# One tanh and one product over both feature halves of the GRU candidate, in place of two each

## The chip, the cores and the metric

One core of one Trainium2 chip. The metric is device time in microseconds of one execution. An execution profiled by the hardware gives the trace; three other runs give the times.

## What is computed

Two layers. The first is a cross attention over two keys (one constant, one made from a condition vector), which comes down to a sigmoid of score differences and is added to x. The second is a gated recurrent unit (GRU) over 64 time steps with batch 64 and 256 features, conditioned on the same vector, its outputs added to x again. The change touches the GRU alone. Cut to that:

```python
def step(h, xs):
    xzt, xrt, xht = xs
    z = jax.nn.sigmoid(xzt + h @ U_z + vz)
    r = jax.nn.sigmoid(xrt + h @ U_r + vr)
    hh = jnp.tanh(xht + r * h @ U + vh)
    h_new = (1.0 - z) * h + z * hh
    return (h_new, h_new)
_, out_t = jax.lax.scan(step, h0, xs)      # 64 steps, h: 64 x 256
```

x is 64 x 64 x 256 (batch, time, feature), float32.

## The kernel before

All engines run programs written by hand, with semaphores between them; nothing reorders them. Features stand on the 128 partitions in two halves (KC = 2, index m for an output half, k for an input half), the batch of 64 in the columns. So a gate's state is a tile of 128 x 2 x 64, and its halves lie in two neighbouring PSUM banks: z in banks 2 and 3, the candidate c in 4 and 5, r in 6 and 7.

The first part (to about 55 us) loads weights and x, turns x, does the attention and leaves x1 in `xT`. GpSimd splits the weights into parts of lower precision. Then come the 64 steps of the GRU in 16 groups of GS = 4 steps, v = 0 to 3. A loop body of two groups is run 7 times; group 0 and group 15 (`last`) are written apart. A gate's bank holds four steps' columns twice (`par`). ScalarE `seed`s them with the condition's term (L528), TensorE adds the projections of x (`project`, 12 matmuls of 128 x 256 per gate and group), and then each step adds h @ U in its own 64 columns (`recur`).

Precision is kept by splitting: h stands as two float16 parts, `h16[0]` (L705) and the remainder `h16[1]` (L709), U as two or three parts, and `rh` = r * h the same. `recur` multiplies parts 0 first, then the remainders. Its matmuls all have line 370 (`add`), as have the projections; the names in the trace tell them apart (`ps<-h,u`, `ps<-rh,u`, `ps<-x_hi,w_hi` and so on).

One step on the engines:

- TensorE (PE): r and z from h, 32 matmuls. `r_pre[m]` and `z_pre[m]` are signalled when a half is complete. Then a transpose of an output y (L427), at v = 1 to 3 a few candidate projections for the next group (`WHILE_RH`), and 20 candidate matmuls from `rh`, which signal `c_pre[0]` and, four matmuls later, `c_pre[1]`. Then the projections of `WHILE_H` that fill the time until the next h is there: 8 of r at v = 0; at v = 1 four of r, one of z, three of c; at v = 2 five of z, three of c; at v = 3 six of z. The c projections of v = 1 and 2 wait for the tanh that reads the same bank (`c_ready`). Then the next step's `recur` from h. The last group has no projections.
- ScalarE (ACT): sigmoid of r for each half (L554), sigmoid of z over both halves in one (L559, the scale read from the tile `unscale`), at v = 3 the seed of r, then tanh for each half (L570, a constant scale). Behind it stand at v = 0 the seed of z, at v = 3 the seed of c, at odd v a copy of the transposed outputs (L542), and at v = 0 the rounding of x1 (L507).
- VectorE (DVE): `rh` and its parts, `keep` = (z - 1) * h (L722), `zc` = z * c for each half (L726), then `in_parts` (L704, L705, L709) makes h = zc - keep and its parts in the order: part 0 of half 0, whole h, part 0 of half 1, the two remainders. Then y = h + x1 (L739), and at v = 0 two subtractions for `x_lo` (L659), one ahead of `keep`, one behind y.

`in_parts` waits per half:

```python
for k in range(KC):
    dve.wait_ge(a_ready[k], a_count)
    if k == KC - 1:
        nc.vector.tensor_tensor(whole, a[:], b, op).then_inc(whole_ready, 1)
    nc.vector.tensor_tensor(parts[0][:, k], a[:, k], b[:, k], op).then_inc(parts_ready[0][k], 1)
```

The very last step (group 15, v = 3) makes only whole h (L731), y, a transpose and the last output copy and store.

Of the kernel before, what the change touches and what calls it, by code (L numbers as in the profile page):

```python
# [36 lines left out]
ALU = mybir.AluOpType  # L37
# [11 lines left out]
H_SCALE = 2.0 ** 10  # L49
# [7 lines left out]
def build(nc, x, condT_vectors, consts, W_qT, W_kv, W_proj, W_z, U_z, C_z, W_r, U_r, C_r, W, U, C_, out):  # L57
# [8 lines left out]
    with ExitStack() as ctx:  # L66
# [96 lines left out]
        c_pre = [sem(f"c_pre{k}") for k in range(KC)]  # L163
        r_ready = [sem(f"r_ready{k}") for k in range(KC)]
        z_ready = sem("z_ready")
        c_ready = [sem(f"c_ready{k}") for k in range(KC)]
        rh_ready = sem("rh_ready")
        rh16_ready = [[sem(f"rh16_{n}_ready{k}") for k in range(KC)] for n in range(2)]
        x_used = sem("x_used")
# [4 lines left out]
        x_lo_ready = sem("x_lo_ready")  # L174
        split = sem("split")
        w_split = sem("w_split")
        zc_ready = [sem(f"zc_ready{k}") for k in range(KC)]
        y_ready = sem("y_ready")
        yT_ready = sem("yT_ready")
        o_ready = sem("o_ready")  # L180
# [80 lines left out]
        def _(pe):  # L261
# [146 lines left out]
            def group(grp, par, first=False, last=False):  # L408
                for v in range(GS):
                    one_more = value(pe, GS * grp + v + 1)  # L410
                    if not (first and v == 0):
                        recur(R, par, v, 0, (0,), h16, h16_ready, one_more)
                        if v == 1 and not last:
                            pe.wait_ge(seeded[Z], grp + 2)
                        recur(Z, par, v, 0, (0,), h16, h16_ready, one_more)
                        recur(R, par, v, 0, (1,), h16, h16_ready, one_more)
                        recur(R, par, v, 1, (0, 1), h16, h16_ready, one_more, r_pre)
                        recur(Z, par, v, 0, (1,), h16, h16_ready, one_more)
                        recur(Z, par, v, 1, (0, 1), h16, h16_ready, one_more, z_pre)

                    if not (first and v < 2):
                        pair = 2 * grp + v // 2 - 1
                        if v % 2 == 0:
                            pe.wait_ge(y_ready, 2 * pair + 2)
                            if not first:
                                pe.wait_ge(o_ready, pair)
                        i = nc.tensor.transpose(ps[:, YT_BANK, (v % 2) * P:(v % 2 + 1) * P],  # L427
                                                y[:, (v // 2 + 1) % 2, v % 2].rearrange("p t b -> p (t b)"), ident)
                        if v % 2:
                            i.then_inc(yT_ready, 1)  # L430
                    if WHILE_RH[v] and not last:
                        project(C, WHILE_RH[v], 1 - par)
                    if not (first and v == 0):
                        if v == 0:
                            pe.wait_ge(seeded[C], grp + 2)
                        recur(C, par, v, 0, (0,), rh16, rh16_ready, one_more)
                        recur(C, par, v, 0, (1,), rh16, rh16_ready, one_more)
                        recur(C, par, v, 1, (0, 1), rh16, rh16_ready, one_more, c_pre)
                    if not last:
                        if v == GS - 1:  # L440
                            pe.wait_ge(seeded[R], grp + 3)
                        for g, which in WHILE_H[v]:
                            if v == 0:
                                pe.wait_ge(x_hi_ready, KC * (grp + 2))
                            if v == 1 and g == R:
                                pe.wait_ge(x_lo_ready, KC * (grp + 2))
                            if g == Z:
                                pe.wait_ge(z_ready, one_more)
                            if g == C:
                                pe.wait_ge(c_ready[max(m for m, k, n in passes(g, which))], one_more)  # L450
                            i = project(g, which, 1 - par)
                        if v == GS - 1:
                            i.then_inc(x_used, 1)
# [22 lines left out]
        def _(act):  # L476
# [68 lines left out]
            def group(grp, par, first=False, last=False):  # L545
                for v in range(GS):
                    one_more = value(act, GS * grp + v + 1)
                    if v == 0 and not (first or last):
                        act.wait_ge(x_used, grp)
                        round_x1(grp + 1, 1 - par, 0)  # L550
                    if not (first and v == 0):
                        for m in range(KC):
                            act.wait_ge(r_pre[m], one_more)
                            nc.scalar.activation(r_g[:, m], gate(R, m, par, v), ACT.Sigmoid,  # L554
                                                 scale=1 / H_SCALE).then_inc(r_ready[m], 1)
                    if v == 0 and not (first or last):
                        round_x1(grp + 1, 1 - par, 1)
                    act.wait_ge(z_pre[KC - 1], one_more)
                    nc.scalar.activation(z_g[:], gate_both(Z, par, v), ACT.Sigmoid,  # L559
                                         scale=unscale[:, 0:1]).then_inc(z_ready, 1)  # L560
                    if first and v == 0:
                        act.wait_ge(x1_ready, 4 * SLICES)
                        for slots in range(2):
                            seed(R, slots)
                    if v == GS - 1 and not last:
                        act.wait_ge(r_ready[KC - 1], one_more)
                        seed(R, par)
                    for m in range(KC):
                        act.wait_ge(c_pre[m], one_more)
                        nc.scalar.activation(c_g[:, m], gate(C, m, par, v), ACT.Tanh,  # L570
                                             scale=1 / H_SCALE).then_inc(c_ready[m], 1)
                    if v == 0 and not last:
                        seed(Z, 1 - par)
                    if v == GS - 1 and not last:
                        act.wait_ge(c_ready[KC - 1], one_more)
                        seed(C, par)
                    if v % 2 and not (first and v < 2):
                        copy_pair(2 * grp + v // 2 - 1)
# [6 lines left out]
        def _(dve):  # L585
# [126 lines left out]
            def group(grp, par, first=False, last=False):  # L712
                for v in range(GS):
                    t = GS * grp + v
                    one_more, two_more = value(dve, t + 1), value(dve, t + 2)
                    now, prev = hs[:, v % 2], hs[:, (v + 1) % 2]
                    if not (first and v == 0):
                        in_parts(rh[:], r_g, prev, ALU.mult, r_ready, one_more, rh_ready, rh16, rh16_ready, one_more)
                    if v == 0 and not (first or last):
                        rest_of_x1(grp + 1, 1 - par, 0)  # L720
                    dve.wait_ge(z_ready, one_more)
                    nc.vector.scalar_tensor_tensor(out=keep[:], in0=z_g[:], scalar=1.0, in1=prev,  # L722
                                                   op0=ALU.subtract, op1=ALU.mult)
                    for k in range(KC):
                        dve.wait_ge(c_ready[k], one_more)
                        nc.vector.scalar_tensor_tensor(out=zc[:, k], in0=z_g[:, k], scalar=H_SCALE, in1=c_g[:, k],  # L726
                                                       op0=ALU.mult, op1=ALU.mult).then_inc(zc_ready[k], 1)
                    if last and v == GS - 1:
                        for k in range(KC):
                            dve.wait_ge(zc_ready[k], one_more)  # L730
                        nc.vector.tensor_tensor(now, zc[:], keep[:], ALU.subtract).then_inc(hs_ready, 1)  # L731
                        dve.wait_ge(hs_ready, two_more)
                    else:
                        in_parts(now, zc, keep[:], ALU.subtract, zc_ready, one_more,
                                 hs_ready, h16, h16_ready, two_more)
                    slot = v // 2
                    if v % 2 == 0 and not first:
                        dve.wait_ge(yT_ready, 2 * grp + slot - 1)
                    nc.vector.scalar_tensor_tensor(  # L739
                        out=y[:, slot, :, v % 2], in0=now, scalar=1 / H_SCALE,  # L740
                        in1=xT[:, :, bass.ds(t, 1), :].rearrange("p k t b -> p k (t b)"),
                        op0=ALU.mult, op1=ALU.add).then_inc(y_ready, 1)
                    if v == 0 and not (first or last):
                        rest_of_x1(grp + 1, 1 - par, 1)
# [74 lines left out]
```

## Time and profile before

| what | value |
|---|---|
| three runs, us | 272.81, 277.58, 279.74 |
| median of them, us | 277.58 |
| profiled execution, first to last instruction (span), us | 268.9 |
| profiled execution's own time | not recorded apart from its span |
| granted TensorE clock, mean | 0.990 |
| PE busy, share of the span | 252.9 us, 94% |
| DVE busy | 193.2 us, 72% |
| ACT busy | 131.5 us, 49% |
| POOL busy | 23.1 us, 9% |

The span runs from the first to the last instruction of the profiled execution; a run's time holds what lies around it too. Busy is the sum of an engine's instructions. Matmuls are pipelined and their ends are modelled, so a short stop between two of them can lie inside the record of the first. In the timeline a row gives start and duration in us, engine, line, operation, output<-inputs, shape and count; several instructions of a kind in a row are merged, and "[0.73 <-DVE h L705]" is idle time ahead of them and what ended it. The time axis starts with the first instruction.

### The profile page before, as it was taken

The page shows a single profiled execution, that of the slowest core. Times are in us where ns is not written, and L with a number is a line of the kernel's source. Part 1 is how long each engine was busy: PE and PEld are TensorE (multiplying, and loading weights), DVE is VectorE, ACT ScalarE, POOL GpSimd, SP SyncE. Part 2 cuts the span into 40 slices and gives each one's busy share as a digit, 9 for nine tenths or more (in the row PEclk, how much of TensorE's full clock was granted, in tenths as well). Part 3 has the DMA queues.
Part 4 walks back from the last instruction along what each step waited for, and adds up shares of the span by engine and source line. Part 5 has one row for each costly group of instructions (what it writes and reads, how often), then busy time and mean ns, then how long its engine had stood idle before and what let it go on. Part 6 is the DMA issues. An engine that isn't in the chain of part 4 may idle for free.

```text
span 268.9 us, 11140 instructions
## 1 busy us (share of the span) xinstructions
PE 252.9 (94%) x4358; PEld 233.3 (87%) x4358; DVE 193.2 (72%) x977; ACT 131.5 (49%) x487; POOL 23.1 (9%) x27
## 2 busy tenths in 40 slices
PE   8899999999999999999999999999999999999760
PEld 4899999999898989898999999898989898989640
DVE  2438746755787888878787878787887878787760
ACT  1048244463646463746464555646463746464330
POOL 0019994000000000000000000000000000000000
PEclk9999999999999999999999999999999999999995
DMA  7999650000000100000000000000000000000001
GB/s 215 256 251 203 141 93 2 0 4 0 2 28 22 30 18 27 18 24 19 19 19 19 19 19 21 19 25 18 25 18 27 18 24 19 19 19 19 22 24 38
DMA packets 12223, 12.16 MB, mean 45 GB/s; under 512 B 432, under 2 KB 12208, under 8 KB 12208
## 3 DMA queue, kind: packets, MB, share of 16 engines
q1 hardware_dynamic: 11664, 11.42, 17.8%
q10 hardware_dynamic: 544, 0.52, 0.6%
q8 instruction: 11, 0.18, 0.3%
q14 instruction: 4, 0.03, 0.1%
HBM read 7.75 MB, written 4.19 MB: 44 GB/s over the span
## 4 chain that ended last, share of the span: by engine, by line
PE 85%; DVE 5%; ACT 3%; issue 2%; DMA 2%; SPq 1%; DVEq 0%; ACTq 0%
PE ps L370 68%; PE ps L361 5%; PE ps L345 3%; PE ps L427 2%; PE ps L320 2%; DMA w_cond<-in_L_cond_C 2%; DVE rh L705 2%; ACT r_g L554 2%; PE ps L290 1%; PE ps L281 1%; PE ps L303 1%; ACT nproj L488 1%; DVE xT L652 1%; PE ps L298 1%; DVE w1m L638 1%
## 5 line engine op out<-in xcount | busy, mean ns | idle before, releaser
L370 PE MATMUL ps<-h,u 128*128 128x64 f16 x2016 | 71.2, 193 | 2.2 <-DVE h L705 2.2
L370 PEld LDWEIGHTS ps<-h,u 128*128 128x128 bf16 x2016 | 63.8, 98 | 6.4 <-DVE h L705 2.5
L370 PE MATMUL ps<-rh,u 128*128 128x64 f16 x1260 | 58.8, 194 | 2.8 <-DVE rh L705 2.6
L370 PEld LDWEIGHTS ps<-rh,u 128*128 128x128 bf16 x1260 | 46.2, 98 | 13.6 <-issue 5.0
L370 PE MATMUL ps<-x_hi,w_lo 128*128 128x256 f32 x192 | 52.3, 294 | 0.0
L370 PE MATMUL ps<-x_hi,w_hi 128*128 128x256 f32 x192 | 51.6, 301 | 0.0
L554 ACT ACTIVATE r_g<-ps 128x64 f32<-128x64 f32 x126 | 21.5, 222 | 59.0 <-PE ps L370 57.3
L705 DVE TENSOR_TENSOR rh<-r_g,hs 128x64 f16<-128x64 f32 x126 | 28.0, 222 | 23.1 <-ACT r_g L554 22.3
L370 PE MATMUL ps<-x_lo,w_hi 128*128 128x256 f32 x192 | 40.6, 294 | 0.0
L570 ACT ACTIVATE c_g<-ps 128x64 f32<-128x64 f32 x128 | 21.9, 223 | 34.0 <-PE ps L370 34.0
L726 DVE SCALAR_TENSOR_TENSOR zc<-z_g,c_g 128x64 f32<-128x64 f32 x128 | 23.1, 222 | 19.5 <-ACT c_g L570 19.5
L370 PEld LDWEIGHTS ps<-x_hi,w_lo 128*128 128x128 f32 x192 | 36.9, 192 | 0.0
L370 PEld LDWEIGHTS ps<-x_hi,w_hi 128*128 128x128 f32 x192 | 35.7, 192 | 0.2 <-ACT ps L528 0.2
L528 ACT COPY ps<-vcond 128x512 f32<-128x512 f32 x50 | 29.4, 591 | 2.0 <-DVE xT L652 1.4
L370 PEld LDWEIGHTS ps<-x_lo,w_hi 128*128 128x128 f32 x192 | 30.0, 192 | 0.0
L705 DVE TENSOR_TENSOR h<-zc,keep 128x64 f16<-128x64 f32 x126 | 27.5, 218 | 0.0
L559 ACT ACTIVATE z_g<-ps,unscale 128x128 f32<-128x128 f32 x64 | 23.6, 369 | 1.6 <-PE ps L370 1.1
L709 DVE TENSOR_TENSOR rh<-rh,rh 128x64 f16<-128x64 f32 x126 | 22.3, 218 | 0.0
L709 DVE TENSOR_TENSOR h<-hs,h 128x64 f16<-128x64 f32 x126 | 22.2, 218 | 0.0
L427 PE MATMUL ps<-cst,y 128*128 128x128 f32 x62 | 19.0, 307 | 0.0
L722 DVE SCALAR_TENSOR_TENSOR keep<-z_g,hs 128x128 f32<-128x128 f32 x64 | 18.2, 284 | 1.1 <-ACT z_g L559 1.1
L739 DVE SCALAR_TENSOR_TENSOR y<-hs,xT 128x128 f32<-128x128 f32 x64 | 18.2, 285 | 0.0
(69 smaller groups left out, 271.6 us busy)
## 6 DMA issues: line engine op xcount, KB each, us to landing
xn<-in_x SPq DMA_DIRECT2D x8, 512.0 KB, 9.0
out<-turned_back SPq DMA_DIRECT2D x32, 128.0 KB
wkv<-in_L_cond_W_kv ACTq DMA_DIRECT2D x2, 256.0 KB, 3.8
w_cond<-in_L_cond_C_r SPq DMA_DIRECT2D x1, 256.0 KB, 4.3
w_cond<-in_L_cond_C_z SPq DMA_DIRECT2D x1, 256.0 KB, 4.6
w_cond<-in_L_cond_C SPq DMA_DIRECT2D x1, 256.0 KB, 5.1
wqT<-in_W_qT SPq DMA_DIRECT2D x1, 256.0 KB, 5.4
wp<-in_L_cond_W_proj SPq DMA_DIRECT2D x1, 256.0 KB, 5.7
```

What stands on the lines that cost most here:

```text
L361: i = mm(bank[:, :, gl * GB:(gl + 1) * GB], nproj[:, gh * 4 + gl, m * P:(m + 1) * P], w1m[:, gh * 4 + gl], start=(gl == 0), stop=True, ski ...
L370: return mm(dst, lhsT, rhs, start=False, stop=False, skip_group_check=True)
L427: i = nc.tensor.transpose(ps[:, YT_BANK, (v % 2) * P:(v % 2 + 1) * P], y[:, (v // 2 + 1) % 2, v % 2].rearrange("p t b -> p (t b)"), ident)
L528: nc.scalar.copy(gate_both(g, par, 0, GS).rearrange("p k (t b) -> p k t b", t=GS), vcond[:, g].rearrange("p k (u b) -> p k u b", u=1).broa ...
L554: nc.scalar.activation(r_g[:, m], gate(R, m, par, v), ACT.Sigmoid, scale=1 / H_SCALE).then_inc(r_ready[m], 1)
L559: nc.scalar.activation(z_g[:], gate_both(Z, par, v), ACT.Sigmoid, scale=unscale[:, 0:1]).then_inc(z_ready, 1)
L570: nc.scalar.activation(c_g[:, m], gate(C, m, par, v), ACT.Tanh, scale=1 / H_SCALE).then_inc(c_ready[m], 1)
L705: nc.vector.tensor_tensor(parts[0][:, k], a[:, k], b[:, k], op).then_inc(parts_ready[0][k], 1)
L709: nc.vector.tensor_tensor(parts[1][:, k], whole[:, k], parts[0][:, k], ALU.subtract).then_inc(parts_ready[1][k], 1)
L722: nc.vector.scalar_tensor_tensor(out=keep[:], in0=z_g[:], scalar=1.0, in1=prev, op0=ALU.subtract, op1=ALU.mult)
L726: nc.vector.scalar_tensor_tensor(out=zc[:, k], in0=z_g[:, k], scalar=H_SCALE, in1=c_g[:, k], op0=ALU.mult, op1=ALU.mult).then_inc(zc_ready ...
L739: nc.vector.scalar_tensor_tensor(out=y[:, slot, :, v % 2], in0=now, scalar=1 / H_SCALE, in1=xT[:, :, bass.ds(t, 1), :].rearrange("p k t b ...
```

## The change

The tanh of both halves becomes one activation over 128 x 128, which reads both PSUM banks and waits for `c_pre[1]` alone (the later of the two signals). The product with z becomes one operation, `zc` over 128 x 128. `c_ready` and `zc_ready` become one semaphore each, which everything waits for that waited for one of the two halves: the product, the parts of h, the seed of c, the c projections of TensorE.

```diff
-        c_ready = [sem(f"c_ready{k}") for k in range(KC)]
+        c_ready = sem("c_ready")
...
-        zc_ready = [sem(f"zc_ready{k}") for k in range(KC)]
+        zc_ready = sem("zc_ready")
...
                             if g == C:
-                                pe.wait_ge(c_ready[max(m for m, k, n in passes(g, which))], one_more)
+                                pe.wait_ge(c_ready, one_more)
...
-                    for m in range(KC):
-                        act.wait_ge(c_pre[m], one_more)
-                        nc.scalar.activation(c_g[:, m], gate(C, m, par, v), ACT.Tanh,
-                                             scale=1 / H_SCALE).then_inc(c_ready[m], 1)
+                    act.wait_ge(c_pre[KC - 1], one_more)
+                    nc.scalar.activation(c_g[:], gate_both(C, par, v), ACT.Tanh,
+                                         scale=1 / H_SCALE).then_inc(c_ready, 1)
                     if v == 0 and not last:
                         seed(Z, 1 - par)
                     if v == GS - 1 and not last:
-                        act.wait_ge(c_ready[KC - 1], one_more)
+                        act.wait_ge(c_ready, one_more)
                         seed(C, par)
...
-                    for k in range(KC):
-                        dve.wait_ge(c_ready[k], one_more)
-                        nc.vector.scalar_tensor_tensor(out=zc[:, k], in0=z_g[:, k], scalar=H_SCALE, in1=c_g[:, k],
-                                                       op0=ALU.mult, op1=ALU.mult).then_inc(zc_ready[k], 1)
+                    dve.wait_ge(c_ready, one_more)
+                    nc.vector.scalar_tensor_tensor(out=zc[:], in0=z_g[:], scalar=H_SCALE, in1=c_g[:],
+                                                   op0=ALU.mult, op1=ALU.mult).then_inc(zc_ready, 1)
                     if last and v == GS - 1:
-                        for k in range(KC):
-                            dve.wait_ge(zc_ready[k], one_more)
+                        dve.wait_ge(zc_ready, one_more)
                         nc.vector.tensor_tensor(now, zc[:], keep[:], ALU.subtract).then_inc(hs_ready, 1)
                         dve.wait_ge(hs_ready, two_more)
                     else:
-                        in_parts(now, zc, keep[:], ALU.subtract, zc_ready, one_more,
+                        in_parts(now, zc, keep[:], ALU.subtract, [zc_ready] * KC, one_more,
                                  hs_ready, h16, h16_ready, two_more)
```

The programs of VectorE and ScalarE, in order, from one step of the GRU (names with an index, as `h_0`, are the parts; `x2` would be two in a row). VectorE before, from the product with z to the next `rh`:

```order
L726 SCALAR_TENSOR_TENSOR zc<-z_g,c_g 128x64 [waits c_ready0]
L726 SCALAR_TENSOR_TENSOR zc<-z_g,c_g 128x64 [waits c_ready1]
L705 TENSOR_TENSOR h_0<-zc,keep 128x64 [waits zc_ready0]
L704 TENSOR_TENSOR hs<-zc,keep 128x128 [waits zc_ready1]
L705 TENSOR_TENSOR h_0<-zc,keep 128x64
L709 TENSOR_TENSOR h_1<-hs,h_0 128x64 [waits hs_ready]
L709 TENSOR_TENSOR h_1<-hs,h_0 128x64 [waits h16_0_ready1]
```

And in the changed program, whose line numbers are lower by one to three:

```order
L724 SCALAR_TENSOR_TENSOR zc<-z_g,c_g 128x128 [waits c_ready]
L704 TENSOR_TENSOR h_0<-zc,keep 128x64 [waits zc_ready]
L703 TENSOR_TENSOR hs<-zc,keep 128x128 [waits zc_ready]
L704 TENSOR_TENSOR h_0<-zc,keep 128x64
L708 TENSOR_TENSOR h_1<-hs,h_0 128x64 [waits hs_ready]
L708 TENSOR_TENSOR h_1<-hs,h_0 128x64 [waits h16_0_ready1]
```

The first part of h, which waited for the product of half 0, now waits for the product of both; nothing behind it has moved. ScalarE before, at v = 1:

```order
L554 ACTIVATE r_g<-ps 128x64 [waits r_pre0]
L554 ACTIVATE r_g<-ps 128x64 [waits r_pre1]
L559 ACTIVATE z_g<-ps,unscale 128x128 [waits z_pre1]
L570 ACTIVATE c_g<-ps 128x64 [waits c_pre0]
L570 ACTIVATE c_g<-ps 128x64 [waits c_pre1]
```

And now:

```order
L554 ACTIVATE r_g<-ps 128x64 [waits r_pre0]
L554 ACTIVATE r_g<-ps 128x64 [waits r_pre1]
L559 ACTIVATE z_g<-ps,unscale 128x128 [waits z_pre1]
L569 ACTIVATE c_g<-ps 128x128 [waits c_pre1]
```

The wait for `c_pre0` is gone with its tanh. TensorE's program has the same instructions in the same order; only the semaphore that the c projections wait for is another.

## Rows read from the trace of the kernel before

**Rows 1.** The page, part 4: the chain that ended last, by engine.
```profile
PE 85%; DVE 5%; ACT 3%; issue 2%; DMA 2%; SPq 1%; DVEq 0%; ACTq 0%
```

**Rows 2.** Waits, whole span: engine line, waited for: us in total, times, longest.
```profile
PE ps L370 <- DVE h L705: 2.2, 3, 0.7
```

**Rows 3.** Timeline, last group, steps v = 2 and 3: start us, us, engine line, what.
```profile
256.97 0.34 ACT L570 ACTIVATE c_g<-ps 128x64 f32<-128x64 f32 x2 [0.70 <-PE ps L370]
...
257.50 0.22 DVE L705 TENSOR_TENSOR h<-zc,keep 128x64 f16<-128x64 f32 x1
...
257.78 1.19 PE L370 MATMUL ps<-h,u 128*128 128x64 f16 x32 [0.73 <-DVE h L705]
...
260.07 0.34 ACT L570 ACTIVATE c_g<-ps 128x64 f32<-128x64 f32 x2 [0.70 <-PE ps L370]
...
260.79 0.29 DVE L731 TENSOR_TENSOR hs<-zc,keep 128x128 f32<-128x128 f32 x1
...
261.12 0.29 DVE L739 SCALAR_TENSOR_TENSOR y<-hs,xT 128x128 f32<-128x128 f32 x1
```

**Rows 4.** Timeline, a full group, v = 3, and the tanh of the step behind.
```profile
159.47 0.34 ACT L570 ACTIVATE c_g<-ps 128x64 f32<-128x64 f32 x2 [0.21 <-PE ps L370]
...
160.01 0.22 DVE L705 TENSOR_TENSOR h<-zc,keep 128x64 f16<-128x64 f32 x1
...
160.28 0.90 PE L370 MATMUL ps<-h,u 128*128 128x64 f16 x22
...
162.57 0.34 ACT L570 ACTIVATE c_g<-ps 128x64 f32<-128x64 f32 x2 [0.51 <-PE ps L370]
```

**Rows 5.** Timeline, the same group, v = 1.
```profile
153.14 0.34 ACT L570 ACTIVATE c_g<-ps 128x64 f32<-128x64 f32 x2 [0.69 <-PE ps L370]
153.40 0.36 DVE L726 SCALAR_TENSOR_TENSOR zc<-z_g,c_g 128x64 f32<-128x64 f32 x2 [0.38 <-ACT c_g L570]
...
153.62 0.40 PE L370 MATMUL ps<-x_hi,w_hi 128*128 128x256 f32 x2
153.67 0.22 DVE L705 TENSOR_TENSOR h<-zc,keep 128x64 f16<-128x64 f32 x1
...
154.09 0.49 PE L370 MATMUL ps<-h,u 128*128 128x64 f16 x11
```

**Rows 6.** Timeline, step 0 and the start of step 1.
```profile
61.41 0.29 DVE L739 SCALAR_TENSOR_TENSOR y<-hs,xT 128x128 f32<-128x128 f32 x1
...
62.76 0.32 PE L370 MATMUL ps<-h,u 128*128 128x64 f16 x5
```

**Rows 7.** Groups by line and shape: xcount | busy us, mean ns | idle before.
```profile
L528 ACT COPY ps<-vcond 128x512 f32<-128x512 f32 x50 | 29.4, 591 | 2.0 <-DVE xT L652 1.4
...
L559 ACT ACTIVATE z_g<-ps,unscale 128x128 f32<-128x128 f32 x64 | 23.6, 369 | 1.6 <-PE ps L370 1.1
L726 DVE SCALAR_TENSOR_TENSOR zc<-z_g,c_g 128x64 f32<-128x64 f32 x128 | 23.1, 222 | 19.5 <-ACT c_g L570 19.5
...
L570 ACT ACTIVATE c_g<-ps 128x64 f32<-128x64 f32 x128 | 21.9, 223 | 34.0 <-PE ps L370 34.0
...
L722 DVE SCALAR_TENSOR_TENSOR keep<-z_g,hs 128x128 f32<-128x128 f32 x64 | 18.2, 284 | 1.1 <-ACT z_g L559 1.1
...
L542 ACT COPY turned_back<-ps 128x256 f32 x28 | 10.3, 369 | 0.0
```

**Rows 8.** Timeline, VectorE around the two `x_lo` subtractions of v = 0.
```profile
149.65 0.42 DVE L659 TENSOR_TENSOR x_lo<-xT,x_hi 128x256 fp32r<-128x256 f32 x1
150.00 0.28 DVE L722 SCALAR_TENSOR_TENSOR keep<-z_g,hs 128x128 f32<-128x128 f32 x1
...
151.54 0.43 DVE L659 TENSOR_TENSOR x_lo<-xT,x_hi 128x256 fp32r<-128x256 f32 x1
...
151.98 0.23 DVE L705 TENSOR_TENSOR rh<-r_g,hs 128x64 f16<-128x64 f32 x1
```

**Rows 9.** Windows in the last group: PE, PEld, DVE, ACT, POOL busy, PEclk, DMA, GB/s.
```profile
251.00:254.00 3.00, 2.29 (x53) 1.87 (x53) 2.34 (x14) 0.95 (x6) 0.00 (x0) 1.00 0.13 40
```

## The prediction

> **What bounds the kernel now.** I read the page's chain of waits first. It gives PE 85% of the span [rows 1], which says "TensorE sets the time, a longer tail on ScalarE and VectorE is hidden". That is too coarse for this change. A matmul's end is modelled some 0.2 us after its start, so a short stop of TensorE is swallowed by the record of the matmul before it. The waits view names only 3 waits of PE for `h` [rows 2], yet each of the 64 time steps is a closed loop: `h` parts, gates r and z, `rh` parts, candidate, tanh, product with z, `h` again. So I went on to the timeline of single steps and compared their lengths, from the first tanh of one step to that of the next.
>
> Three kinds of steps are seen, and they give the slack:
> - Last group (no projections left to fill TensorE): tanh at 256.97, next at 260.07, so 3.10 us [rows 3]. PE idles 0.73 us and starts on `h` at 257.78, some 0.27 after the first `h` part was started at 257.50 [rows 3]. This is the bare latency of the loop.
> - v = 3 of a full group: tanh at 159.47, next at 162.57 [rows 4], again 3.10. The `h` part starts at 160.01 and PE takes it at 160.28 [rows 4], 0.27 later: PE waits here too, in a gap that no wait row shows.
> - v = 0, 1, 2 of a full group: from 153.14 [rows 5] to 159.47 [rows 4] two steps take 6.33, that is 3.165 each. The `h` part starts at 153.67, would be usable at 153.94, and PE comes to it at 154.09 [rows 5]: PE is late, by 0.15 at this part. Later parts have less slack. What counts is the length of the step: 3.165 against a loop of 3.10, so the loop may grow by only 0.067 before it sets these steps too.
>
> So the loop already sets 18 steps (15 with v = 3 in the full groups, 3 at the end), and 44 others hide 0.067 us of it. Step 0 is apart: its y, which comes behind all `h` parts, starts at 61.41, and PE takes `h` at 62.76 [rows 6], so over a microsecond is free there. 18 + 44 + 1 are the 63 handovers of `h`.
>
> **The change on the loop.** PE's order is untouched. Its 20 candidate matmuls end with two signals, the second 0.12 us behind the first. This is read from ScalarE: the pair of tanhs lasts 0.34, one lasts 0.22, so the second starts 0.12 after the first [rows 5, 7]. All times below count from the first tanh of before.
> - Before: tanh 0.225, product with z of half 0 at 0.26 (153.40 - 153.14), `h` part 0 at 0.53 (153.67 - 153.14; in the last group 257.50 - 256.97 as well) [rows 3, 5]. Half 0 runs ahead while half 1 is still in its tanh. This pipelining is what the change gives up.
> - After: the one tanh waits for the second signal and starts at 0.12. It lasts t. Handover to VectorE takes 0.03 to 0.04 (0.26 - 0.225). The one product has the form of `keep`, a scalar_tensor_tensor of 128x128 f32 at 284 ns [rows 7]. A dependent VectorE operation starts 0.035 to 0.04 after its source ends (260.79 + 0.29, then 261.12) [rows 3]. Then `h` part 0 starts at 0.12 + t + 0.03 + 0.285 + 0.035 = 0.47 + t.
> - t is the one price that the trace does not show: there is no activation of 128x128 over two PSUM banks with a constant scale. Bounds: not under the narrow tanh, 0.222, and not over z_g, 0.369, same width, same two PSUM banks, but its scale is read from a tile (`unscale`) [rows 7]. The copies have no such tile and grow with width from 0.369 at 256 columns to 0.591 at 512, that is 0.87 ns a column [rows 7]; put on the narrow tanh, 64 more columns are 0.055, so t = 0.277. Had z_g's 0.147 over the narrow one been width, it would be 2.3 ns a column, which the copies contradict; the scale tile explains the rest. I take 0.277.
> - So `h` part 0 starts at 0.747 in place of 0.53: the loop grows by X = 0.215. The parts behind it (whole h, part 1, the two remainders) follow in the same order at the same spacing, so all move by X.
>
> z_g's 0.09 over my 0.277 is weighed by the rows as above; beside it, the Trainium skill ("ScalarE: Activation LUTs", section "Table sets: the hidden batching unit") gives an ACTIVATE with immediate scale and bias 186 ns + 0.833 ns a column, and about 93 ns more for each pointer operand. The trace agrees to 17 ns with both of its forms. By that rule the wide tanh is 0.293, an estimate, and the sum would be 1 us higher than mine; if the wide tanh's bias were a pointer, it would be the price of the first rival below. The rest does without it.
>
> **The sum.** Steps that the loop sets pay X whole: 18 x 0.215 = 3.9 us. The 44 others pay X - 0.067 = 0.148: 6.5 us. Step 0 pays nothing. Tail: the last whole h starts 0.72 after the last tanh (260.79 - 260.07 [rows 3]), then 0.747: 0.03. In all 10.4 us; every step but the first becomes 3.315 long. Span 268.9 + 10.4 = 279.3. The profiled execution's own time is not listed apart from its span; the runs' median lies 8.7 over that span (3.9 to 10.8 by run), and I carry this over: 277.58 + 10.4 = 288.0.
>
> What costs nothing, and its cover:
> - Projections into the candidate's banks now wait for the whole tanh instead of half 0's. At v = 1 the first of them starts 0.12 behind the matmul at 153.62, that is 0.60 after the first tanh [rows 5]; the one tanh is done at 0.40, and some 0.06 are added for the signal (VectorE's `h` part takes 0.22 of the 0.27 up to PE's start [rows 3]). 0.14 to spare (0.05 with z_g's price). At v = 2 as well five matmuls stand ahead of the first of them; at v = 0 and v = 3 there are none behind the tanh.
> - ScalarE behind the tanh at v = 3: seeding the candidate banks starts about 0.06 later, the next r sigmoid 0.215 later, so its queue gains room. VectorE has one product instead of two, 0.285 in place of 0.36 [rows 5, 7].
> - VectorE at v = 0: y and an `x_lo` subtraction stand between `h` and the next `rh`. They move by X, the r gate by X - 0.067. The queue frees 0.35 after an `x_lo` starts (149.65 to 150.00), so at 151.89, and `rh` starts at 151.98 [rows 8]: 0.09 spare against 0.067 needed. That cover is thin; were the queue 0.02 us slower, the 15 steps would pay 0.3 us together.
>
> **Rivals.**
> 1. The wide tanh costs what z_g costs, 0.369. For it: same shape, same two banks, the nearest row by form. Against: the scale tile, the copies' slope. X = 0.307: 18 x 0.307 + 44 x 0.240 = 16.1 us, time 293.7. Chance 0.15.
> 2. Not slower (within 2%): width is free on both engines at this size, tanh 0.222 and product 0.222, because a fixed cost rules. Then X = 0.12 + 0.222 + 0.03 + 0.222 + 0.035 - 0.53 = 0.10, and TensorE's 0.067 hides most of it in 44 steps: 1.8 + 1.5 = 3.3 us, 280.9. It decides if X falls under about 0.135. For it: the duration of a narrow operation is mostly fixed. Against: VectorE's 222 at 64 columns (zc) and 284 at 128 (keep) [rows 7] is a measured slope, so only the tanh could be free, which gives X = 0.16 and 7.0 us. Chance 0.07.
> 3. TensorE's lead is larger than I read, so that the 44 steps hide more: the change would then cost little outside the 18, 3.9 us, 281.5. For it: the chain gives PE 85% [rows 1] and PE's first wait has 0.15 slack [rows 5]. Against: step lengths. Chance 0.04.
> 4. TensorE, idle more often, is granted its lower clock, 1.2 for 2.4 GHz. Against: in 251 to 254, with 2.29 busy of 3.00, the granted clock is 1.00 [rows 9], and no step here will be idler. Its matmuls would take twice as long, over 300. Chance 0.01.
>
> **How the numbers follow.** My forecast has 0.73: 288.0, its own range 285 to 290.5 by t between 0.25 and 0.30 and by the runs. The runs of before alone spread from 272.81 to 279.74, so 2% (5.6 us) is about what a measurement tells from no change: the border is 283.1. The range runs from 283.0 (tanh free, a low median) to 293.8 (rival 1), leaving the low ends of rivals 2 and 3, the high end of 1 and rival 4 out. Slower by over 2%: forecast and rival 1 nearly whole, 0.90. Within 2%: rivals 2 and 3 less a share, and a low draw of the runs, 0.09. Faster by over 2% needs `h` earlier than now, for which no row speaks: 0.01.
>
> **What would show it.** In the changed kernel: c_g x64 with a mean near 277 ns (369: rival 1; 222: rival 2); zc x64 near 285; `h` part 0 started 0.63 after the tanh starts; PE takes it 0.27 after that at every v; tanh to tanh 3.31 to 3.32 in all steps behind the first, at v = 3 and in the last group as well. If steps at v = 0 to 2 stay near 3.17 while v = 3 grows, the hidden share was larger than 0.067. If PE stops before the candidate projections at v = 1 or 2, the merged signal has a price that I put at nothing. If `rh` at v = 1 starts as `x_lo` leaves the queue, VectorE's thin cover is gone.

## The result, and the profile after

The changed kernel takes 285.43 us (median of 4 runs, 281.92 to 289.50) against 277.2 us of the kernel before. The ratio is 1.039, with a 95% interval of 1.035 to 1.044: slower by 3.9%. The forecast was 288.0 us, with a range of 283.0 to 293.8. In a part of the runs TensorE's clock is at its lower level for some microseconds ahead of the GRU (in the trace of e4_after the granted clock is 0.50, 1.2 GHz, from 10 to 20 us); the ratio leaves these out, the medians don't. Where experiments are compared below it is by the stretch from the first tanh to the last, in which the granted clock is 1.00 in the trace of every kernel here.

The profiled execution took 281.92 us, its span is 280.0, that is 11.1 more than before. From the first to the last tanh it is 211.0 us (60.2 to 271.2) against 200.1 (60.1 to 260.2), so all but some 0.2 us of the loss is in the GRU's steps. Of the groups by line, these answer to [rows 7]; the last two numbers ahead of the idle time are busy us and mean ns.

```profile
L724 DVE SCALAR_TENSOR_TENSOR zc<-z_g,c_g 128x128 f32<-128x128 f32 x64 | 18.7, 293 | 29.7 <-ACT c_g L569 28.1
...
L569 ACT ACTIVATE c_g<-ps 128x128 f32<-128x128 f32 x64 | 17.8, 278 | 41.3 <-PE ps L370 41.3
...
L559 ACT ACTIVATE z_g<-ps,unscale 128x128 f32<-128x128 f32 x64 | 23.6, 369 | 1.6 <-PE ps L370 1.1
```

Both engines have less to do, ScalarE 17.8 us of tanh in place of 21.9, VectorE 18.7 us of products in place of 23.1, and the kernel is slower. The wide tanh is at 278 ns, with z_g still at 369 beside it.

The timeline of the changed kernel, a full group, v = 1 and then v = 3, answers to [rows 5] and [rows 4]:

```profile
158.19 0.28 ACT L569 ACTIVATE c_g<-ps 128x128 f32<-128x128 f32 x1 [0.81 <-PE ps L370]
158.50 0.29 DVE L724 SCALAR_TENSOR_TENSOR zc<-z_g,c_g 128x128 f32<-128x128 f32 x1 [0.55 <-ACT c_g L569]
158.54 0.40 PE L370 MATMUL ps<-x_hi,w_hi 128*128 128x256 f32 x2
...
158.82 0.22 DVE L704 TENSOR_TENSOR h<-zc,keep 128x64 f16<-128x64 f32 x1
...
159.10 1.19 PE L370 MATMUL ps<-h,u 128*128 128x64 f16 x32
...
164.84 0.28 ACT L569 ACTIVATE c_g<-ps 128x128 f32<-128x128 f32 x1 [0.32 <-PE ps L370]
...
165.47 0.22 DVE L704 TENSOR_TENSOR h<-zc,keep 128x64 f16<-128x64 f32 x1
...
165.75 1.19 PE L370 MATMUL ps<-h,u 128*128 128x64 f16 x32
...
168.16 0.28 ACT L569 ACTIVATE c_g<-ps 128x128 f32<-128x128 f32 x1 [0.63 <-PE ps L370]
```

The reader is to see three things. The `h` part starts 0.63 after the tanh at v = 1 and at v = 3. PE takes it 0.28 later at both, where before it came 0.42 later at v = 1 (TensorE was late) and 0.27 later at v = 3. And a step is 3.325 at v = 1 and 2 (158.19 to 164.84, two steps) and 3.32 at v = 3 (164.84 to 168.16): the loop now sets all of them. Over all groups the averages are 3.326 at v = 0 to 2 and 3.324 at v = 3, against 3.165 and 3.103 before. That PE waits is again nearly absent from the waits view, which names 4 waits of its matmuls and 18 of its weight loads:

```profile
PEld ps L370 <- DVE h L704: 8.5, 18, 1.1
...
PE ps L370 <- DVE h L704: 3.0, 4, 1.0
```

The last group and its end, which answer to [rows 3]:

```profile
267.92 0.28 ACT L569 ACTIVATE c_g<-ps 128x128 f32<-128x128 f32 x1 [0.81 <-PE ps L370]
...
268.56 0.23 DVE L704 TENSOR_TENSOR h<-zc,keep 128x64 f16<-128x64 f32 x1
...
268.84 1.19 PE L370 MATMUL ps<-h,u 128*128 128x64 f16 x32 [0.96 <-DVE h L704]
...
271.24 0.28 ACT L569 ACTIVATE c_g<-ps 128x128 f32<-128x128 f32 x1 [0.81 <-PE ps L370]
...
271.88 0.29 DVE L728 TENSOR_TENSOR hs<-zc,keep 128x128 f32<-128x128 f32 x1
```

PE's idle time ahead of `h` has grown from 0.73 to 0.96, by 0.23, and the step from 3.10 to 3.32.

### The profile page after: what moved, and what is told of

Same layout as the page of the kernel before. It is cut to its first block, busy times and chain, and to the rows that moved or that the text cites. A ratio compares the mean times of both kernels' runs of the same rounds, so it can differ in the third digit from the quotient of the medians.

```text
span 280.0 us, 11011 instructions
## 1 busy us (share of the span) xinstructions
PE 261.1 (93%) x4358; PEld 236.7 (85%) x4358; DVE 194.3 (69%) x913; ACT 126.8 (45%) x423; POOL 23.8 (8%) x27
## 4 chain that ended last, share of the span: by engine, by line
PE 82%; DVE 7%; ACT 4%; issue 2%; DMA 2%; SPq 1%; DVEq 0%
PE ps L370 64%; PE ps L361 5%; PE ps L345 4%; PE ps L320 3%; PE ps L427 2%; DVE zc L724 2%; ACT c_g L569 2%; DMA w_cond<-in_L_cond_C 2%; DVE rh L704 2%; DVE h L704 2%; ACT r_g L554 2%; PE ps L290 1%; PE ps L303 1%; PE ps L281 1%; DVE xT L651 1%
## 5 line engine op out<-in xcount | busy, mean ns | idle before, releaser
L370 PE MATMUL ps<-h,u 128*128 128x64 f16 x2016 | 74.8, 194 | 5.0 <-DVE h L704 3.0
L370 PEld LDWEIGHTS ps<-h,u 128*128 128x128 bf16 x2016 | 67.4, 98 | 14.2 <-DVE h L704 8.5
L724 DVE SCALAR_TENSOR_TENSOR zc<-z_g,c_g 128x128 f32<-128x128 f32 x64 | 18.7, 293 | 29.7 <-ACT c_g L569 28.1
L569 ACT ACTIVATE c_g<-ps 128x128 f32<-128x128 f32 x64 | 17.8, 278 | 41.3 <-PE ps L370 41.3
```

The costliest lines, as they stand in the source:

```text
L370: return mm(dst, lhsT, rhs, start=False, stop=False, skip_group_check=True)
L569: nc.scalar.activation(c_g[:], gate_both(C, par, v), ACT.Tanh, scale=1 / H_SCALE).then_inc(c_ready, 1)
L724: nc.vector.scalar_tensor_tensor(out=zc[:], in0=z_g[:], scalar=H_SCALE, in1=c_g[:], op0=ALU.mult, op1=ALU.mult).then_inc(zc_ready, 1)
```

## The experiments

The theory: the change lengthens a closed loop by X; a step that the loop sets pays X, one that TensorE sets pays what of X goes over its lead of 0.067 us. The rivals: the merges cost independently of each other; TensorE hides more; or the wide operations hurt TensorE itself. "First to last" is the time from the first tanh to the last; a wide tanh of step 0 starts 0.14 later than the first narrow one, so 0.14 is added where a kernel with the wide tanh is compared with one without. Each value is from one trace; the changed kernel was traced twice, and the two differ by 0.2 to 0.3 us. e5_tile_scale, e8_bare_before and e9_bare_after were executed once.

| kernel | tanh | product | first to last, us | over before |
|---|---|---|---|---|
| before | halves | halves | 200.1 | |
| e1_wait | halves, both wait for the second signal | halves | 204.7 | 4.6 |
| e2_tanh | wide | halves | 207.7 | 7.7 |
| e3_product | halves | wide, two waits | 212.5 | 12.4 |
| e10_product_one_wait | halves | wide, one wait | 208.1 | 8.0 |
| after | wide | wide | 211.0 | 11.0 |
| e4_after | the same kernel again | wide | 211.2 | 11.2 |
| e5_tile_scale | wide, scale from a tile | wide | 216.5 | 16.5 |
| e6_fill_before | as before, TensorE given more | halves | 212.2 | |
| e7_fill_after | as after, TensorE given more | wide | 215.1 | |
| e8_bare_before | as before, TensorE given less | halves | 196.2 | |
| e9_bare_after | as after, TensorE given less | wide | 210.0 | |
| e11_move_z | as before, one z matmul moved | halves | 199.1 | -1.0 |

**The lead of half 0 alone (e1_wait).**

```diff
-                        act.wait_ge(c_pre[m], one_more)
+                        act.wait_ge(c_pre[KC - 1], one_more)
```

> The kernel before, but the tanh of half 0 waits for the later of the two candidate signals, as the wide tanh does. Nothing is merged. Theory (loop latency X, of which the lead of half 0 is the first part): the tanh of half 0 starts 0.12 later, all behind it moves by 0.12; steps set by the loop pay 0.12 (18 of them), the 44 others 0.12 - 0.067 = 0.054, in all 4.6 us, tanh to tanh 3.22 everywhere, ratio 1.016. Rival (TensorE's lead hides far more than 0.067, or the lead of half 0 is worth nothing because half 1 comes last anyway): span within 2.5 us of before, steps at v = 0 to 2 still 3.165.

4.6 us, as worked out, and steps of 3.22 at every v: one wait that ends 0.12 us later on one engine, with no instruction more or less. The two lowest runs are 276.24 and 276.26 us, against 271.29, 271.30 and 271.92 of the kernel before beside them.

**The tanh alone (e2_tanh).** The tanh is the changed kernel's, the two products stay and both wait for the one semaphore.

> The kernel before with only the tanh merged; the product with z stays in halves. Theory: both halves of c are there 0.12 + 0.278 + 0.03 = 0.43 after the old first tanh, product of half 0 starts then, h part 0 comes 0.278 later (the two products' issue), at 0.71 in place of 0.535: X = 0.17, 18 x 0.17 + 44 x 0.107 = 7.8 us, steps 3.275. Rival (the merges cost independently, and the tanh's part is only its signal and width): the same 7.8 here, but then 7.8 plus the product's own part would make more than the 11.1 us of the full change; see the product alone.

7.7 us, step 3.27 (tanh at 152.58, next at 155.85):

```profile
152.58 0.28 ACT L569 ACTIVATE c_g<-ps 128x128 f32<-128x128 f32 x1 [0.81 <-PE ps L370]
152.89 0.36 DVE L725 SCALAR_TENSOR_TENSOR zc<-z_g,c_g 128x64 f32<-128x64 f32 x2 [0.55 <-ACT c_g L569]
...
153.16 0.22 DVE L704 TENSOR_TENSOR h<-zc,keep 128x64 f16<-128x64 f32 x1
...
155.85 0.28 ACT L569 ACTIVATE c_g<-ps 128x128 f32<-128x128 f32 x1 [0.33 <-PE ps L370]
```

**The product alone (e3_product), a miss, and what it was (e10_product_one_wait).**

```diff
                     for k in range(KC):
                         dve.wait_ge(c_ready[k], one_more)
-                        nc.vector.scalar_tensor_tensor(out=zc[:, k], in0=z_g[:, k], scalar=H_SCALE, in1=c_g[:, k],
-                                                       op0=ALU.mult, op1=ALU.mult).then_inc(zc_ready[k], 1)
+                    nc.vector.scalar_tensor_tensor(out=zc[:], in0=z_g[:], scalar=H_SCALE, in1=c_g[:],
+                                                   op0=ALU.mult, op1=ALU.mult).then_inc(zc_ready, 1)
```

> The kernel before with only the product merged; the tanh stays in halves. Theory: the product starts when half 1's tanh is done, at 0.12 + 0.22 + 0.035 = 0.378, and h part 0 comes 0.327 later (as in the changed kernel), at 0.705: X = 0.17, 7.6 us, steps 3.27. With the tanh alone also near 7.8, the two merges share the loss of half 0's lead: together 11.1 and not 15. Rival (costs add): this one is 11.1 - 7.8 = 3.3 us, steps near 3.19.

Measured: 12.4 us, more than the full change, ratio 1.048 (1.039 to 1.057). Neither theory has that. Its steps are 3.35 and not 3.27. The trace shows a queue instruction of VectorE that no other kernel has in its looped steps, and the product late:

```profile
L725 DVEq EVENT_SEMAPHORE  x64: 21/21/21, 68.3 to 280.7; - x64
```
```profile
153.08 0.34 ACT L570 ACTIVATE c_g<-ps 128x64 f32<-128x64 f32 x2 [0.70 <-PE ps L370]
153.52 0.29 DVE L726 SCALAR_TENSOR_TENSOR zc<-z_g,c_g 128x128 f32<-128x128 f32 x1 [0.57 <-ACT c_g L570]
...
153.85 0.22 DVE L705 TENSOR_TENSOR h<-zc,keep 128x64 f16<-128x64 f32 x1
```

The product has two semaphores to wait for, and one of the waits became an instruction of its own. (The kernel before has one such instruction, once, in its very last step, L730, where whole h waits for both products; the changed kernel, with one wait there, has none.) The second tanh starts at 153.20 (0.12 behind the first) and the product at 153.52, 0.32 later. So the fault was in the experiment. The next kernel takes out the first of the two waits, which the second covers:

```diff
-                    for k in range(KC):
-                        dve.wait_ge(c_ready[k], one_more)
+                    dve.wait_ge(c_ready[KC - 1], one_more)
```

> e3_product missed: its steps are 3.347 and not 3.27. Its trace shows a separate semaphore instruction of VectorE (the wait for the second half's tanh) and the product 0.066 behind it, as an instruction holds one wait and the product had two. Here the product waits for the second half's tanh alone (ScalarE does its two tanhs in order, so the first is done too). Theory: h part 0 starts 0.584 after the second tanh starts in place of 0.650, steps 3.275, first to last tanh 7.6 to 8.0 us over before. Rival (the product over both halves is itself dearer when the tanhs are narrow, by reading c right behind ScalarE's write): steps stay at 3.34.

8.0 us. Second tanh at 152.80, product at 153.05, 0.25 later:

```profile
152.68 0.34 ACT L570 ACTIVATE c_g<-ps 128x64 f32<-128x64 f32 x2 [0.70 <-PE ps L370]
153.05 0.29 DVE L725 SCALAR_TENSOR_TENSOR zc<-z_g,c_g 128x128 f32<-128x128 f32 x1 [0.50 <-ACT c_g L570]
...
153.38 0.22 DVE L705 TENSOR_TENSOR h<-zc,keep 128x64 f16<-128x64 f32 x1
```

The product still takes 0.29 and the steps are 3.276, so the rival of a dearer product falls. One superfluous wait in front of a looped instruction had cost 12.4 - 8.0 = 4.4 us, 0.07 in each of 62 steps. And the two merges do not add: 7.7 and 8.0 alone, 11 together. Each alone gives up the same thing, half 0's lead, which e1_wait prices at 4.6; beyond it the wide tanh costs 7.7 - 4.6 = 3.1 and the wide product 8.0 - 4.6 = 3.4, and 4.6 + 3.1 + 3.4 = 11.1 is the full change.

**The changed kernel once more (e4_after).**

> The changed kernel once more, beside the three on the same chip. Theory: span 11.1 us over before, steps 3.325, ratio 1.035 to 1.045. Rival (a part of the 11.1 us is the chip of that run): a span that differs by over 1 us.

The stretch from first to last tanh is 211.2, 0.2 off that of the first trace. The span of this profile, 288.6, is longer by what happened ahead of the GRU: its first tanh is at 68.6 and not at 60.2, and the granted clock is 0.50 from 10 to 20 us, where it was 1.00 in the first trace. By the span the rival would have seemed right, but the steps, 3.330 on average against 3.326, account for only 0.2 to 0.3 us.

**What the scale tile costs (e5_tile_scale).**

```diff
+        one_over = sb("one_over", [P, 1])
...
-                                         scale=1 / H_SCALE).then_inc(c_ready, 1)
+                                         scale=one_over[:, 0:1]).then_inc(c_ready, 1)
...
+            nc.vector.memset(one_over[:], 1 / H_SCALE)
```

> The changed kernel, but the wide tanh reads its scale from a tile of one column (set once to the same constant), as z's sigmoid does. My reading of the rows (z_g's 369 ns holds some 0.09 for the scale tile): the tanh takes 0.37, each of the 62 looped steps grows by 0.092 to 3.417, span 5.7 us over the changed kernel. Rival (z_g is slow for another reason, its function or its place in the queue): the tanh stays near 278 ns and the span within 0.5 us.

```profile
L570 ACT ACTIVATE c_g<-ps,one_over x64: 367/367/370, 68.9 to 285.4; 128x128 f32<-128x128 f32 x64
```

The columns behind the count are minimum, median and maximum in ns, and the first and last start. The same tanh over the same two banks takes 367 in place of 278 ns and the loop 5.5 us more (216.5 - 211.0), which is 62 x 0.089. So the 0.09 by which z_g's 369 lies over the wide tanh is the price of the tile, and the first rival's price was that of another form of instruction.

**More work for TensorE (e6_fill_before, e7_fill_after).**

```diff
+                        for _ in range(3):
+                            mm(ps[:, 1, 0:256], zeros[:, 0:P], zeros[:, 0:256], start=True, stop=True)
                         for g, which in WHILE_H[v]:
```

> The kernel before, with 3 more matmuls of 128x256 bf16 zeros into an unused PSUM bank ahead of each step's last projections, groups 0 to 14: TensorE is given some 0.33 us more in each step. Theory: TensorE sets all steps of the full groups, about 3.50 at v = 0 to 2 and 3.35 at v = 3, span about 268.9 + 60 x 0.33 = 288 or somewhat less. Made for comparison with the changed kernel under the same filler.

> The changed kernel with the same filler. Theory (the cost is loop latency that shows only where TensorE has nothing left): with TensorE late by more than 0.225 in every full group, the change costs only in the last group: 3 x 0.225 + 0.05 = 0.7 us over the kernel before with filler, not 11. Rival (the wide operations cost TensorE itself, by bank or port conflicts with its writes to the candidate's banks, or by the merged signal in front of the candidate projections): the difference stays at several us.

The difference is 215.1 + 0.14 - 212.2 = 3.0 us, neither 0.7 nor 11. Both expectations missed, this one and the 3.50 and 3.35 of the kernel before with filler. The filler was mis-sized: from the first of its matmuls to the next projection are 0.25 and not 0.33 (179.37 to 179.62), and at v = 3, where TensorE had time to spare, it lengthens the kernel before only to 3.17 (176.28 to 179.45), under the changed kernel's loop:

```profile
176.28 0.34 ACT L572 ACTIVATE c_g<-ps 128x64 f32<-128x64 f32 x2 [0.21 <-PE ps L370]
...
179.37 0.49 PE L443 MATMUL ps<-zeros 128*128 128x256 bf16 x3
179.45 0.34 ACT L572 ACTIVATE c_g<-ps 128x64 f32<-128x64 f32 x2 [0.51 <-PE ps L370]
179.62 0.36 PE L370 MATMUL ps<-x_hi,w_hi 128*128 128x256 f32 x1
...
182.86 0.34 ACT L572 ACTIVATE c_g<-ps 128x64 f32<-128x64 f32 x2 [0.70 <-PE ps L370]
```

At v = 0 (179.45 to 182.86) a step is 3.41, and in the changed kernel with filler 3.41 as well (160.78 to 164.19, v = 1):

```profile
160.78 0.28 ACT L571 ACTIVATE c_g<-ps 128x128 f32<-128x128 f32 x1 [0.81 <-PE ps L370]
...
164.19 0.28 ACT L571 ACTIVATE c_g<-ps 128x128 f32<-128x128 f32 x1 [0.81 <-PE ps L370]
```

Over all groups v = 0 to 2 average 3.41 in both. So where TensorE sets the step, the change costs nothing; what is left is v = 3, 15 x (3.325 - 3.17) = 2.3, and three steps of the last group, 0.7: 3.0. The rival that the wide operations hurt TensorE falls with that.

**Less work for TensorE (e8_bare_before, e9_bare_after).** The projections of x inside the groups are left out but for one z matmul at v = 3, so the gates of groups 1 to 15 lack x; only the times of these two kernels are used.

```diff
-            WHILE_RH = [None, slice(0, 2), slice(5, 7), slice(10, 12)]
-            WHILE_H = [((R, slice(0, 8)),),
...
+            WHILE_RH = [None, None, None, None]
+            WHILE_H = [(), (), (), ((Z, slice(11, 12)),)]
```

> The kernel before without the projections of x inside the GRU's groups, but for one z matmul at v = 3 (so x is missing from the gates of groups 1 to 15). No step is then set by TensorE. Theory: tanh to tanh 3.10 at every v, span 3 us shorter through the 44 steps and about 1 us more in step 0. Rival (there is no common loop time under the projections): steps of other lengths than 3.10.

> The changed kernel without the same projections. Theory: the loop's growth is not hidden anywhere, so the change costs 62 x 0.225 = 14.0 us over the bare kernel before, 3 us more than the 11.1 with projections; the 3 us are what TensorE hid (44 x 0.067). Steps 3.325, as with projections. Rival (the 0.067 is no cover and the loop simply grew by less): the same 11 us as with projections.

196.2 and 210.0: the change costs 13.8 + 0.14 = 13.9 us here, 62 x 0.225, against 11.0 with projections. The steps are 3.10 and 3.325 at every v. The 3 us between are what TensorE's lead hides, 44 x 0.067. In the bare kernel before, where nothing covers a wait, the waits view at last counts every one:

```profile
PE ps L370 <- DVE h L702: 41.9, 62, 0.7
```

In the bare changed kernel PE is busy 125.67 of 180 us and the granted clock (the 1.00) does not fall:

```profile
80.00:260.00 180.00, 125.67 (x2894) 103.68 (x2892) 138.38 (x733) 87.87 (x308) 0.00 (x0) 1.00 0.07 20
```

**The lead, moved (e11_move_z).** Halves as before; one of z's projections goes from v = 2 to v = 3.

```diff
-                       ((Z, slice(1, 6)), (C, slice(7, 10))),
-                       ((Z, slice(6, 12)),)]
+                       ((Z, slice(1, 5)), (C, slice(7, 10))),
+                       ((Z, slice(5, 12)),)]
```

> The kernel before (tanh and product in halves), with one of z's projections moved from v = 2 to v = 3. It tests the cover as a length: TensorE sets v = 2 by 0.067 and has some 0.15 to spare at v = 3 before that step would grow. Theory: the step at v = 2 falls from 3.167 to 3.10, v = 3 stays at 3.10: 15 x 0.067 = 1.0 us less, faster than before by 0.3 to 0.4%. Rival (at v = 3 TensorE is already in the way, as one matmul is 0.12 and the idle seen there 0.08): v = 3 grows by 0.04 and 0.4 us are left.

1.0 us less from first to last tanh; two traces of one kernel differed by 0.2 to 0.3. The ratio is 0.994 (0.991 to 0.997), so it is faster than the kernel before, if by little: the fastest of the kernels here that leave nothing out. The steps show where: at v = 2 they average 3.107 in place of 3.166, and at v = 3 3.107 in place of 3.103, as here:

```profile
159.68 0.34 ACT L570 ACTIVATE c_g<-ps 128x64 f32<-128x64 f32 x2 [0.21 <-PE ps L370]
...
160.21 0.22 DVE L705 TENSOR_TENSOR h<-zc,keep 128x64 f16<-128x64 f32 x1
160.54 1.15 PE L370 MATMUL ps<-h,u 128*128 128x64 f16 x32
...
162.79 0.34 ACT L570 ACTIVATE c_g<-ps 128x64 f32<-128x64 f32 x2 [0.51 <-PE ps L370]
```

PE takes `h` 0.33 after the part was started and not 0.27, and yet the step grows by 0.01 at most. So the first part of h is not what decides. TensorE came 0.06 late to it here and the step hardly grew; it comes 0.15 late at v = 1 of the kernel before, and that step is 0.06 over the bare loop. Some 0.08 of lateness at the first part costs nothing, an estimate from these two. That PE then waits for a later part fits, but no row here names that wait.

## Why the prediction came out, step by step

The mechanism held; the distance of the medians held in part by luck, as the last points say.

- The three kinds of steps, 18 set by the loop and 44 by TensorE with 0.067 hidden: held. (The prediction's own rows give 3.165 - 3.10 = 0.065 for its 0.067; the averages above give 0.063, and the bare pair 2.9 / 44 = 0.066.) The bare kernels show the common 3.10 and 3.325 (62 x 0.225 between them), and the difference of 3 us against the full kernels is the hidden share. The 44 steps paid 3.326 - 3.165 = 0.161, the 18 paid 0.221 to 0.225.
- The price of the tanh, 0.277 between 0.222 and 0.369: measured 278. The reason given, that z_g pays for its scale tile, was an argument from the copies then; e5_tile_scale shows it, 367 against 278 ns. The figures that the prediction takes from the Trainium skill ("ScalarE: Activation LUTs") stand there in the section "What ACT_TABLE_LOAD costs"; its estimate of 293 ns for the wide tanh came out 15 ns too high, and its 93 ns for a pointer operand close to the 89 measured.
- X was mis-sized by some 0.01: by the steps it is 0.221 to 0.225 and not 0.215, and the sum is 18 x 0.225 + 44 x 0.158 = 11.0 us, not 10.4. The product was taken from `keep` at 0.284 to 0.285 and takes 0.293, but by the averages over all steps the first `h` part moved by just the 0.215 forecast: it starts 0.637 after the wide tanh, which starts 0.115 and not 0.12 behind the old first one (2.407 in place of 2.292 after PE takes `h`), and before it started at 0.537 and not 0.53. What came on top lies behind it. PE takes the part 0.28 later in every step now, where at v = 3 of before it took it 0.274 later on average. (In the last group of before it was 257.78 - 257.50 = 0.28 by the rows, which the prediction read as 0.27.) This gap averages 0.281 to 0.284 in every kernel with the wide product, against 0.271 to 0.277 at v = 3 in those with the narrow ones. The `h` parts themselves take 221 ns in place of 218, which would be some 6 ns for the first of each pair alone (an estimate); the rest of the cause is open.
- The tail, forecast at 0.03: now 0.12 + (271.88 - 271.24) = 0.76 against 0.72, so 0.04.
- What was to cost nothing cost nothing. At v = 1 the first c projection starts 0.12 behind the matmul at 158.54, 0.47 after the tanh's start, which is done at 0.28: no wait. VectorE's thin cover at v = 1 held: `x_lo` starts at 156.54, the queue is free 0.35 later at 156.89, and `rh` starts at 156.91, 0.25 after the sigmoid of r at 156.66, as before (151.72 to 151.98). So r_g still releases it, and steps at v = 0 are no longer than the others:

```profile
156.54 0.42 DVE L658 TENSOR_TENSOR x_lo<-xT,x_hi 128x256 fp32r<-128x256 f32 x1
...
156.91 0.23 DVE L704 TENSOR_TENSOR rh<-r_g,hs 128x64 f16<-128x64 f32 x1
```

- Carrying the 8.7 us between median and span over was the weakest step. In every run of every kernel here the time lies 1.8 to 2.6 us over that run's own span, so most of the 8.7 was no fixed addition to a span: it was the distance of the traced execution from the median one. The medians moved by 8.2 us (277.2 to 285.43) and the span by 11.1. So the forecast of 288.0 was 2.6 too high while its sum of 10.4 was 0.6 too low, and where in the range a median of four runs fell was luck: the same kernel's next four runs had a median of 288.35.
- The rivals: a tanh at z_g's price, refuted by 278 ns; free width on both engines, refuted by 278 and 293 against 222; a larger lead of TensorE, refuted by the steps and by the bare pair; a lower clock in the loop, refuted by a granted clock of 1.00 in the loop of every trace.

## What to carry to other kernels

In a closed loop over several engines an engine's busy time does not tell what a change to it costs; here merging two halves saved instructions and lost the overlap of one half's second operation with the other half's first. Measure the length of a step in its different surroundings before asking what is hidden: the difference in length between a step that TensorE sets and one that the loop sets is the cover, and everything over it is paid once a step. Take a price from a row with the same kinds of operands, not only the same shape.

## What the runs showed that was not expected

- A second semaphore wait in front of one VectorE instruction became an instruction of its own and delayed the product by 0.07 us (0.32 in place of 0.25 behind the second tanh), 4.4 us over the loop.
- An operation that a semaphore released took a little longer here than one that stood behind another in the queue. The wide products take 293 ns against 284 for `keep`, which has other operands. But the subtraction that makes whole h has the same operands and shape in every step: it takes 285 ns in 63 steps, where it follows other work in the queue, and 292 in the very last, where it starts on its semaphore (283 and 292 in the changed kernel). What the 8 ns are is not shown.

```profile
L704 DVE TENSOR_TENSOR hs<-zc,keep 128x128 f32<-128x128 f32 x63 | 17.9, 285 | 0.0
...
L731 DVE TENSOR_TENSOR hs<-zc,keep x1: 292/292/292, 260.8 to 260.8; 128x128 f32<-128x128 f32 x1
```

- The costs of the two merges on this loop are not a sum: 7.7 and 8.0 alone, 11.0 together.
